# Sandwich layer on 8 cores: PSUM banks taken in turn, work at the stage borders reordered, token evictions moved to ScalarE

### What is the reference?

```python
x = L0_attn_x                                    # [4, 8192, 1024] float32
x = x + layernorm(attn(layernorm(x)))            # 16 heads of 64
x = x + layernorm(ffn(layernorm(x)))
# attn: q = x@Wq; k, v from (x@Wdown)@Wup; rope on q and k, position t
#   att[b,t,h,g] = q[b,t,h].k[b,t,g] / 8, softmax over g (heads, same token)
#   out = att @ v, then @ Wout
# ffn: gate = x@wg.T, up = x@wu.T, out = (silu(gate)*up) @ wd.T
#   wg, wu [3072,1024], wd [1024,3072]: int32 from -127 to 127, times 1/127
```

### What was edited?

1. In odd rounds all PSUM banks of the feed-forward are swapped (0 to 3 with 4 to 7), in units, down products, turned blocks and evictions. The first two units of a round wait for the evictions of their own banks, one by one, and no longer for all evictions of the round before.
2. The first down product waits for the next-to-last `hb` pair only, and for the last pair at its tenth chunk.
3. Two token blocks of the next round are loaded from piece 20 on (26 before), their statistics are taken in units 18 and 20 (both in 21 before), and ScalarE applies the first in unit 22.
4. VectorE makes the third sum of hidden blocks (`hsum(t, 2)`) ahead of the next token sums and statistics.
5. The stores of the down weights' sums are issued by GpSimd and no longer by SyncE.
6. In the last attention tile ScalarE copies out the turned token blocks ("F" jobs), and VectorE makes their sums one slot later.

```diff
-        _side = A_COUNT if _j[0] in "LKQV" else V_COUNT
+        _side = A_COUNT if _j[0] in "LKQVF" else V_COUNT
...
# SyncE
-            def down_store(i):
...
-                sp.wait_ge(S["g_prep"], i + 1)
-                sp.dma_start(dn_s[:, 12 + c:84:60, hf, :], q).then_inc(sem, 16)
-                sp.dma_start(dn_s[:, c, hf, :], o[:, 0, :]).then_inc(sem, 16)
-                sp.dma_start(dn_s[:, 24 + c:72:12, hf, :], o[:, 1:5, :]).then_inc(sem, 16)
...
-                    if t == 0 and 5 <= k < 21:
-                        for i in range(3 * (k - 5) // 2, 3 * (k - 4) // 2):
-                            down_store(NPREP_A + i)
...
-                        for i in {26: (0, 1), 28: (2, 3), 30: (4, 5), 33: (6, 7)}.get(k, ()):
+                        for i in {20: (0, 1), 28: (2, 3), 30: (4, 5), 33: (6, 7)}.get(k, ()):
                             f_load(8 * (t + 1) + i)
# GpSimd, at the end of the sums of down_prep(i)
+                sem = S["dout%d" % (i % 2)]
+                c, hf = divmod(i - NPREP_A, 2)
+                gp.dma_start(dn_s[:, 12 + c:84:60, hf, :], q[:, 0:4:3, :]).then_inc(sem, 16)
+                gp.wait_ge(S["g_prep"], i + 1)
+                gp.dma_start(dn_s[:, c, hf, :], o[:, 0, :]).then_inc(sem, 16)
+                gp.dma_start(dn_s[:, 24 + c:72:12, hf, :], o[:, 1:5, :]).then_inc(sem, 16)
                 if i + 3 < NPREP:
                     if i >= NPREP_A + 1:
                         wait_down_stored(gp, i - NPREP_A - 1)
# TensorE
-                    b0 = 4 * (u % 2)
+                    b0 = 4 * ((u + t) % 2)
...
-                            if u < 2 and t > 0:
-                                pe.wait_ge(S["d_d"], 24 * t)
-                                pe.wait_ge(S["d_a"], 12 * t)
+                            if u == 0 and t > 0:
+                                pe.wait_ge(S["d_d"], 24 * (t - 1) + 12 + mi + 1)
+                            elif u == 1 and t > 0:
+                                pe.wait_ge(S["d_d"], 24 * (t - 1) + 16 + 2 * mi + 2)
...
-                    s0 = 0 if M in ("M4", "M1", "M7", "M5") else 4
+                    s0 = (0 if M in ("M4", "M1", "M7", "M5") else 4) ^ (4 * (t % 2))
...
-                                pe.wait_ge(S["u_h"], 11 * (t + 1))
+                                pe.wait_ge(S["u_h"], 11 * t + 10)
...
+                            if M == "M4" and tb == 0 and c == 10:
+                                pe.wait_ge(S["u_h"], 11 * (t + 1))
# ScalarE
+                    if kind == "F":
+                        l, q = divmod(FBLOCK[c], 4)
+                        act.copy(xB[:, :, :, l, q * 128:(q + 1) * 128],
+                                 psbf[:, 5 + J % 3, :].rearrange("p (j k q) -> p j k q",
+                                                                 j=2, k=4)
+                                 ).then_inc(S["a_job"], 1)
+                        continue
...
+                    if t + 1 < FT and u == 22:
+                        f_apply(8 * (t + 1))
...
-                    f_apply(nf)
                     f_apply(nf + 1)
# VectorE
-                if n >= F_AT + 6 and n % 2 == 0 and F < 8 and F % 2 == 1:
+                if n >= F_AT + 7 and n % 2 == 1 and F < 8 and F % 2 == 1:
                     f_sums(F // 2)
...
-                    if t + 1 < FT and u == 21:
-                        f_stats(8 * (t + 1))
-                        f_stats(8 * (t + 1) + 1)
+                    if t + 1 < FT and u in (18, 20):
+                        f_stats(8 * (t + 1) + u // 2 - 9)
...
-                    f_evict(nf + 2, 3)
-                    f_evict(nf + 3, 2)
+                    f_evict(nf + 2, X + 3)
+                    f_evict(nf + 3, X + 2)
+                dve.wait_ge(S["d_m"], 28 * t + 8)
+                hsum(t, 2)
+                if nf:
                     f_sums(nf // 2 + 1)
                     f_stats(nf + 4)
                     f_stats(nf + 5)
-                dve.wait_ge(S["d_m"], 28 * t + 8)
-                hsum(t, 2)
```

More of the change, by code:

```diff
@@ L359, in piece @@
                 sp.dma_start(ring[:, g % NRING, :], src).then_inc(S["r%d" % (g % NRING)], 16)
-            def down_store(i):
-                q, o = pinb[:, i % 4, 0:4:3, :], poutb[:, i % 2, :, :]
-                sem = S["dout%d" % (i % 2)]
-                c, hf = divmod(i - 48, 2)
-                sp.wait_ge(S["g_prep"], i + 1)
-                sp.dma_start(dn_s[:, 12 + c:84:60, hf, :], q).then_inc(sem, 16)
-                sp.dma_start(dn_s[:, c, hf, :], o[:, 0, :]).then_inc(sem, 16)
-                sp.dma_start(dn_s[:, 24 + c:72:12, hf, :], o[:, 1:5, :]).then_inc(sem, 16)
             for n in range(FIRST, LAST):
@@ L858, in _ @@
                             e = ("M4", "M2", "M7", "M6").index(M)
-                            bank = (7 if M in ("M4", "M7") else 3) - (tb - 1)
+                            bank = ((7 if M in ("M4", "M7") else 3) - (tb - 1)) ^ (4 * (t % 2))
                             if M == "M4":
@@ L988, in _ @@
                         z_apply(8 * (t - 1) + 4 + u)
+                    if t + 1 < FT and u == 22:
+                        f_apply(8 * (t + 1))
+                X, Y = 4 * (t % 2), 4 - 4 * (t % 2)
                 nf = 8 * (t + 1) if t + 1 < FT else None
                 if nf:
-                    f_apply(nf)
                     f_apply(nf + 1)
@@ L1000, in _ @@
                     act.wait_ge(S["d_m"], 28 * t + tb + 1)
-                    act.copy(cd[:, tb, 0:512], psap[:, tb, :]).then_inc(S["d_a"], 1)
+                    act.copy(cd[:, tb, 0:512], psap[:, X + tb, :]).then_inc(S["d_a"], 1)
                 if nf:
@@ L1006, in _ @@
                     act.wait_ge(S["d_m"], 28 * t + 8 + tb + 1)
-                    act.copy(cd[:, 4 + tb, 512:1024], psap[:, tb, :]).then_inc(S["d_a"], 1)
+                    act.copy(cd[:, 4 + tb, 512:1024], psap[:, X + tb, :]).then_inc(S["d_a"], 1)
                 if nf:
@@ L1012, in _ @@
                     act.wait_ge(S["d_m"], 28 * t + 16 + tb + 1)
-                    act.copy(cd[:, tb, 512:1024], psap[:, 4 + tb, :]).then_inc(S["d_a"], 1)
+                    act.copy(cd[:, tb, 512:1024], psap[:, Y + tb, :]).then_inc(S["d_a"], 1)
                 if nf:
@@ L1036, in evict @@
                 bank = 5 + J % 3
[L1037 to L1042, removed]
+                if kind == "X":
                     ev = dve.tensor_copy(xlnT[:, :, b * 128:(b + 1) * 128],
@@ L1068, in f_sums @@
                 if P < 4:
-                    dve.wait_ge(S["v_job"], V_COUNT[JOB_AT[("F", 0, 2 * P + 1)]])
+                    dve.wait_ge(S["a_job"], A_COUNT[JOB_AT[("F", 0, 2 * P + 1)]])
                 else:
@@ L1215, in _ @@
                 if nf:
-                    f_evict(nf, 7)
-                    f_evict(nf + 1, 6)
+                    f_evict(nf, Y + 3)
+                    f_evict(nf + 1, Y + 2)
                     f_sums(nf // 2)
@@ L1231, in _ @@
                         dve.wait_ge(S["yo1"], 32 * 4 * t)
-                    dve.tensor_tensor(cd[:, 4 + tb, 0:512], psap[:, 4 + tb, :],
+                    dve.tensor_tensor(cd[:, 4 + tb, 0:512], psap[:, Y + tb, :],
                                       cd[:, tb, 0:512], ALU.add).then_inc(S["d_d"], 1)
                 if nf:
-                    f_evict(nf + 2, 3)
-                    f_evict(nf + 3, 2)
+                    f_evict(nf + 2, X + 3)
[3 more added lines that the diff above has]
+                if nf:
                     f_sums(nf // 2 + 1)
@@ L1244, in _ @@
                     dve.tensor_tensor(cd[:, 4 + tb, 512:1024], cd[:, 4 + tb, 512:1024],
-                                      psap[:, 4 + tb, :], ALU.subtract
+                                      psap[:, Y + tb, :], ALU.subtract
                                       ).then_inc(S["d_d"], 1)
@@ L1251, in _ @@
                     dve.tensor_tensor(cd[:, tb, 0:512], cd[:, tb, 0:512],
-                                      psap[:, tb, :], ALU.add).then_inc(S["d_d"], 1)
+                                      psap[:, X + tb, :], ALU.add).then_inc(S["d_d"], 1)
                 if nf:
-                    f_evict(nf + 4, 7)
-                    f_evict(nf + 5, 6)
+                    f_evict(nf + 4, Y + 3)
+                    f_evict(nf + 5, Y + 2)
                     f_sums(nf // 2 + 2)
@@ L1264, in _ @@
                     dve.tensor_tensor(cd[:, 4 + tb, 512:1024], cd[:, 4 + tb, 512:1024],
-                                      psap[:, 4 + tb, :], ALU.add).then_inc(S["d_d"], 1)
+                                      psap[:, Y + tb, :], ALU.add).then_inc(S["d_d"], 1)
                     z_stats(8 * t + tb, 24 * t + 12 + tb + 1)
                 if nf:
-                    f_evict(nf + 6, 3)
-                    f_evict(nf + 7, 2)
+                    f_evict(nf + 6, X + 3)
+                    f_evict(nf + 7, X + 2)
                     f_sums(nf // 2 + 3)
@@ L1275, in _ @@
                     dve.tensor_tensor(cd[:, tb, 512:1024], cd[:, tb, 512:1024],
```

(4 more changed lines are left out.)

### What did one profiled run look like?

One profiled execution on the slowest core, in us unless ns is written; L12 is line 12 of the kernel. 1 busy time (PEld: TensorE's weight loads), 2 busy tenths in 40 slices (PEclk: granted clock), 3 DMA queues, 4 the chain that ended last, 5 costly groups with the idle time before them and its releaser, 6 DMA issues.

```text
span 1619.0 us, 31582 instructions; the slowest of 8 cores (1593.8 to 1619.0 us)
## 1 busy us (share of the span) xinstructions
PE 1387.3 (86%) x10368; PEld 622.0 (38%) x10368; DVE 1130.4 (70%) x1730; ACT 670.1 (41%) x1234; POOL 571.1 (35%) x748
## 2 busy tenths in 40 slices
PE   2778898898796559988788999898999988999994
PEld 1334444444343224333333444343444333444442
DVE  2257767767857867665766878857788757778846
ACT  1565665665563324333213544312544312544312
POOL 2166667567655435653124200015200014300005
PEclk9999999999897679999899999989999989999997
DMA  8799989999959548998357744447744446744446
GB/s 145 149 212 239 251 235 213 245 233 222 249 130 283 169 134 208 237 247 268 104 192 247 233 158 143 159 167 263 220 158 139 167 163 222 249 170 145 131 160 205
DMA packets 145599, 318.30 MB, mean 197 GB/s; under 512 B 46112, under 2 KB 81952, under 8 KB 145440
## 3 DMA queue, kind: packets, MB, share of 16 engines
q1 hardware_dynamic: 131984, 291.63, 57.0%
q0 software_dynamic: 13456, 24.65, 10.7%
HBM read 257.51 MB, written 74.97 MB: 205 GB/s over the span
## 4 chain that ended last, share of the span: by engine, by line
PE 60%; DVE 13%; DMA 10%; issue 7%; POOL 6%; SPq 2%; ACT 1%; DVEq 0%; POOLq 0%; ACTq 0%
PE ps L791 28%; PE ps L851 13%; PE ps L670 7%; PE ps L663 4%; DMA dn_s<-poutb 3%; DMA yld<-y_s 2%; DMA xin<-x 2%; DVE stF L1028 2%; PE ps L640 1%; DVE hs L1161 1%; PE ps L649 1%; DVE ob L1048 1%; DVE stZ L1028 1%; DVE st L1028 1%; DVE aoT L1099 1%
## 5 line engine op out<-in xcount | busy, mean ns | idle before, releaser
L791 PE MATMUL ps<-xS,ring 128*128 128x512 bf16 x1920 | 467.9, 385 | 35.1 <-DVE cd L1277 18.1
L791 PEld LDWEIGHTS ps<-xS,ring 128*128 128x128 bf16 x1920 | 176.1, 98 | 296.2 <-issue 121.9
L851 PE MATMUL ps<-ring,hs 128*128 128x512 bf16 x960 | 223.6, 393 | 12.1 <-DVE hs L1161 12.1
L791 PE MATMUL ps<-xB,ring 128*128 128x512 bf16 x768 | 202.4, 387 | 0.0
L496 POOL TENSOR_SCALAR mvF<-mvF 128x1 f32<-128x1 f32 x32 | 24.9, 777 | 477.1 <-DVE mvF L1031 475.8
L670 PE MATMUL ps<-w_o,aoT 128*128 128x512 bf16 x512 | 136.7, 415 | 44.9 <-DVE aoT L1099 43.9
L970 ACT COPY gpost<-ps 128x512 f32<-128x512 f32 x96 | 56.3, 587 | 235.9 <-PE ps L791 235.3
L851 PEld LDWEIGHTS ps<-ring,hs 128*128 128x128 bf16 x960 | 95.8, 101 | 130.7 <-issue 29.2
L663 PE MATMUL ps<-xlnT,w_q 128*128 128x512 bf16 x512 | 121.6, 383 | 7.2 <-ACT v_tm L909 7.1
L894 ACT ACTIVATE pex<-ps,nmx 128x64 bf16<-128x64 f32 x512 | 117.2, 327 | 14.7 <-DVE nmx L1090 14.7
L791 PEld LDWEIGHTS ps<-xB,ring 128*128 128x128 bf16 x768 | 76.4, 99 | 94.6 <-issue 7.0
(11 more groups left out here) (104 smaller groups left out, 2129.6 us busy)
## 6 DMA issues: line engine op xcount, KB each, us to landing
ring<-gu_s SPq DMA_DIRECT2D x96, 896.0 KB, 6.5
ring<-dn_s SPq DMA_DIRECT2D x48, 896.0 KB, 5.5
xin<-x SPq DMA_DIRECT2D x64, 256.0 KB, 7.9
xres<-x SPq DMA_DIRECT2D x64, 256.0 KB, 5.5
y_s<-ob SPq DMA_DIRECT2D x32, 512.0 KB, 6.3
y<-cd SPq DMA_DIRECT2D x64, 256.0 KB, 4.9
gu_s<-pout SPq DMA_DIRECT2D x48, 320.0 KB, 7.1
yres<-y_s SPq DMA_DIRECT2D x26, 512.0 KB, 7.0
```

Source lines behind the costliest of these rows:

```text
L791: mm = pe.matmul(psap[:, bank, :], ring[:, g % NRING, w0:w0 + 128], rhs, start=(k == 0 and M not in ("M7", "M6")), stop=(k == 3), skip_gro ...
L851: mm = pe.matmul(psap[:, bank, :], lhsT, ring[:, g % NRING, r * 512:(r + 1) * 512], start=(c == 0 and M not in ("M7", "M6")), stop=(c == 1 ...
```

### How fast was the old version?

| | |
|---|---|
| median of 3 runs | 1620.53 us (1617.09 to 1621.38) |
| profiled execution, its own time | 1620.52 us |
| its span, slowest core (5) | 1619.0 us |
| spans of the eight cores | 1593.8 to 1619.0 us |
| mean granted TensorE clock, core 5 | 0.934 |
| TensorE busy | 1387.3 us (86%) |
| VectorE busy | 1130.4 us (70%) |
| ScalarE busy | 670.1 us (41%) |
| GpSimd busy | 571.1 us (35%) |
| chain that ended last | PE 60%, DVE 13%, DMA 10%, issue 7%, POOL 6% |
| feed-forward stage of core 5 | from about 614 us to the end of the span |

### What happened to the run time?

The kernel now needs 3.7% less time.

| | before | after |
|---|---|---|
| median | 1618.81 us (4 runs, 1613.27 to 1621.38) | 1557.31 us (4 runs, 1555.63 to 1563.32) |
| ratio | | 0.9631, 95% interval 0.9593 to 0.9669 |
| profiled execution, its own time | 1620.52 us | 1555.95 us |
| its span, slowest core | 1619.0 us (core 5) | 1554.0 us (core 0) |
| mean of the eight cores' spans | 1606.4 us | 1547.1 us |

What follows compares the result with a forecast made beforehand. TensorE was taken to set the end of the feed-forward stage, with gaps at borders and the round 0 weight ring. Stops and restarts 56, round 0 3, attention tile 2: 61 us, so 1560 us, range 1540 to 1588.

Steps and rivals of the forecast that it cites:

- 18.1 us wait for evictions between rounds: At three borders between feed-forward rounds, TensorE's wait for the last evictions, 18.1 us, should vanish with the banks swapped.
- 12.1 us wait for the third hidden sum: In the feed-forward, three waits of 12.1 us go because the sum no longer stands behind statistics waiting for a load.
- two later stops of 3.8 us on `hb`: Of 13.9 us on `hb`, the two later stops, 7.6 us together, go with the earlier load and statistics.
- Slow restarts: Matmuls run slowly after each feed-forward stop of TensorE; eight stops at about 2.2 us were to give 18 us.
- ring waits of 14.5 us: Round 0: weight-ring waits go, GpSimd finishes some 15 us later, TensorE gains about 3 us, stopping before the first down product.
- The earlier load: With earlier statistics, it removes the two later `hb` stops, 7.6 us; the first, 6.3 us, was said to belong to round 0.
- Moving the copies and sums of the last attention tile: In the last attention tile, moving the eight copies and sums was put at 2 us.
- wait for ScalarE at the third turned token block: TensorE's wait for ScalarE at the third turned block was expected to stay; no gain was counted.
- The way to the other side: GpSimd's stores land late, two blocks take 17 us or more, first down product about 60 us later: 1625 us; slower 0.03.

### Why the prediction held, and which of its steps missed

The forecast was 1560 us with a range of 1540 to 1588; 1557.31 us was measured. The main cause of the outcome is that TensorE no longer stops at the borders of the feed-forward rounds: between the first down product of round 0 and that of round 3, 37.8 us of waits and 21 us of slow matmuls behind stops are gone, 58.8 of the 65.0 us by which the span of the slowest core became shorter. With the full eviction wait, the old place of the third hidden sum and the late load of the next token blocks put back together, the kernel took 1624.04 us beside 1626.39 us for the kernel before, so that nothing measurable was left of the gain.

- *The 18.1 us wait for evictions between rounds vanishes.* It did. With that wait alone put back, three stops of together 17.9 us returned and the kernel was 20 us slower (ratio to before 0.9752 against 0.9631).
- *The 12.1 us wait for the third hidden sum goes with the new order.* It did; with the old order alone put back the kernel was 12 us slower, with 9.8 us of such waits on its slowest core.
- *The two later stops of 3.8 us on `hb` (the hidden blocks that the first down product reads) go with the earlier load.* They did; units of round 1 took 147.9 us where they had taken 153.9. With load, statistics and apply of the first token blocks put back late, and the finer wait for the last hidden pair kept, stops of up to 3.9 us returned.
- *Slow restarts give 18 us more, eight of 2.2 us.* Close: 21 us, behind nine stops, as the one on `hb` in round 0 counts too. In the 4 us behind the stop ahead of round 1 the granted clock was 0.50, and 10 matmuls ran where 20 run at 1.00.
- *The ring waits of 14.5 us go, GpSimd ends some 15 us later, TensorE gains about 3 us in round 0.* The sizes held and one step missed. The ring waits went. GpSimd's last sum ended at 757.4 us and no longer at 742.5 in the mean of the eight cores, 15 us later (19 us between the two slowest cores). The first down product started 4.9 us earlier on the slowest core, of which 4.4 us were won in round 0, and 6.0 us were won there in the mean. But the stop does not stand "before the first down product", as forecast: it stands in unit 23, 24.2 us long, because ScalarE's apply in unit 22 waits for a factor that GpSimd makes only after the last down weight. The prediction followed only the way through the stored weights. The misplaced stop cost next to nothing: with that apply moved behind unit 23, TensorE stood 34.0 us ahead of the first down product, which followed GpSimd's last sum by 9.6 us in the mean of the cores and not by 10.7, and the time was the same (ratio 0.9626).
- *The earlier load is worth the later two stops.* Mis-sized: the prediction gave it 8 us and their restarts, and nothing in round 0. With it alone undone the kernel was 20 us slower by the ratios, and round 0 took 184.3 us up to its first down product in the mean of the cores, against 175.7: GpSimd's later end delays the down pieces, and a load that queues behind them is delayed as well. In the kernel before it was 181.7 us, so the gain in round 0 holds only because load and statistics were moved ahead of those pieces. Neither this error nor the misplaced stop reached the sum, which took round 0 as a whole; that they did not is luck.
- *Moving the copies and sums of the last attention tile brings 2 us.* Not tested alone, and not shown. The first unit began 1.7 us earlier in the mean of the cores (592.3 us against 594.0), but runs with the same attention stage had means from 586.9 to 596.1 us. Together with the stores, the swap by itself and the finer wait for the last hidden pair it is worth -1 to 7 us.
- *The wait for ScalarE at the third turned token block stays.* It did: 8.7 us in three, 8.4 before.
- *The way to the other side (stores from GpSimd that take 17 us or more for two blocks)* did not come. Over the whole round two blocks took 12.2 us. Late in it GpSimd took 5.45 us a block, set by its own work: 2.9 us of sums and 2.6 us of issuing (740.6, 743.4 and 746.0 us bound them).

Whether the stores belong on GpSimd was left open by the forecast's sum. With them issued by SyncE again, and all else as changed, ring waits of 11 to 19 us returned, the 24 us stop went, and the time was the same within its interval (0.9611 against 0.9631). So that part of the change is not shown to bring anything.

### What carries over to other kernels?

A stop of TensorE, where it sets the time, is worth its own length and the slow stretch behind it; here that added more than half again (37.8 us of waits, 21 us of slow matmuls), some 2 us a stop. Let a stage begin in the PSUM banks that were emptied first, and wait for each bank's own eviction: a swap without the finer wait brought nothing. In an in-order engine, put what the next matmul needs ahead of everything that waits for a load, and issue a load ahead of transfers that themselves wait for a slow producer; before removing a wait, look whether a second way from the same producer ends at the same time.

### What did the runs show of the hardware?

Issuing the stores kept GpSimd busy for 0.56 to 0.78 us each, three for a block, where the load had taken 0.58 us; the next sum began only when the last issue had ended. From the first sum to the end of the last, its 24 blocks took 144.8 us on the slowest core (620.1 to 764.9), 6.0 us each, against 5.3 us before (619.4 to 745.9). The Trainium skill, page "GPSIMD Engine Reference", section "When to use GPSIMD", lists the making of DMA descriptors among GpSimd's own duties; the rows of its issues agree.

The full clock was also gone behind a stop that was far shorter than the 24.2 us of round 0. The wait at the third turned block, still there after the change, was 3.08 us long in round 1. The granted clock was 1.00 from 1010.0 us to the end of the stop at 1024.1 and 0.65 from there to 1029.0, a mean of its two levels, and the 12 matmuls behind it took 4.03 us where 12 take 2.75 us:

```profile
1024.14 1.01 PE L751 MATMUL ps<-ident,xl 128*128 128x128 bf16 x8 [3.08 <-ACT xl L878]
1024.94 4.03 PE L850 MATMUL ps<-ring,hs 128*128 128x512 bf16 x12
```

The slow stretch hardly grew with the stop. Behind these 3.08 us the eight transposes and 12 matmuls took 1.7 us more than at full clock (the transposes took 1.01 us, where eight take 0.61). Behind the 24.2 us in round 0 the 12 matmuls took 3.57 + 1.35 us, where 8 take 1.89 and 4 take 1.03: 2.0 us more.
